# A limit on the loads under way in the second part of a stream: SP waits for an earlier load to land before it issues the next

## What was changed

`ALL_LOADS` lists every load in the order of issue, and `size_of` gives its columns (one column of 128 partitions is 512 bytes). `landed_before` counts back from a load until the columns of it and of those before it pass `limit_at`; SP then waits for the landing of the load at which they passed. Up to piece 22 the limit is the whole ring (16,384 columns), from piece 23 on it is 3328 columns (1.7 MB; `X_TO` is 19). With pieces of 1024 columns, three are on their way at most. The three direct loads fall under the same limit, and don't wait for one another.

```diff
@@ -111,6 +111,36 @@
 RAW_NEEDS = {load: AT[RINGED[over]] + 1 if over >= 0 else 0 for load, over in zip(RINGED, RAW_OVER)}
 HEAD_PLACE, HEAD_OVER = around([columns(i) for i in range(len(PIECES))], HEAD_COLUMNS)
 REST_PLACE, REST_OVER = around([columns(i) for i in range(len(PIECES))], REST_COLUMNS)
+
+
+
+def limit_at(i):
+    return RAW_COLUMNS if i < X_TO + 4 else 3328
+
+
+def size_of(load):
+    what, n = load
+    if what == "own":
+        return OWN_SIZES[n] * F
+    return LATE_SIZES[n] * F if what == "late" else columns(n)
+
+
+ALL_LOADS = LOADS + [("direct", n) for n in range(len(DIRECTS))]
+ALL_SIZES = [size_of(load) for load in LOADS] + [blocks * P for _, _, blocks in DIRECTS]
+
+
+def landed_before(at):
+    what, n = ALL_LOADS[at]
+    limit = limit_at(len(PIECES) if what == "direct" else max(m for w, m in ALL_LOADS[:at + 1] if w == "adj") if at else 0)
+    on_their_way = ALL_SIZES[at]
+    for before in range(at - 1, -1, -1):
+        on_their_way += ALL_SIZES[before]
+        if on_their_way > limit:
+            return ALL_LOADS[before]
+    return None
+
+
+LANDED_BEFORE = {ALL_LOADS[at]: landed_before(at) for at in range(len(ALL_LOADS))}
 
 
 RESIDUAL_AT, LAY_AT = 9, 11
@@ -248,6 +278,9 @@
                 if load in RAW_NEEDS and RAW_NEEDS[load]:
 
                     sp.wait_ge(rest_ready, RAW_NEEDS[load])
+                if LANDED_BEFORE[load]:
+
+                    sp.wait_ge(landed[LANDED_BEFORE[load]], 16)
                 if what == "own":
                     source = x_own[:, own_columns(n)]
                 elif what == "late":
@@ -258,6 +291,10 @@
                 if load == ("adj", H_BEFORE - 1):
                     sp.dma_start(residual[:, :], h).then_inc(h_landed, 16)
             for n, (_, _, blocks) in enumerate(DIRECTS):
+                before = LANDED_BEFORE["direct", n]
+                if before and before[0] != "direct":
+
+                    sp.wait_ge(landed[before], 16)
                 source = adj[DIRECT_ENDS[n] - P * P * blocks:DIRECT_ENDS[n]].rearrange("(p w) -> p w", p=P)
                 sp.dma_start(direct[n][:, :], source).then_inc(direct_landed[n], 16)
             for u in range(2):
```

## The computation

```python
def reference(x, adj, h):
    ALPHA = 0.1
    y = (1.0 - ALPHA) * (adj @ x) + ALPHA * h
    return _layernorm(x + y, axis=-1)      # over the 128 columns, eps 1e-5
```

## Baseline

| What | Value |
|---|---|
| Time, median of 3 runs | 135.32 us (134.74 to 136.97) |
| Time of the profiled execution | 135.15 us |
| Its span on the slowest core (131.5 to 133.4 us over the cores) | 133.4 us |
| Busy: PE, DVE, ACT | 104.6, 89.8, 75.8 us |
| Moved by the DMA engines, mean rate | 38.88 MB, 292 GB/s |
| Chain that ended last: DMA, PE, ACT, DVE | 54%, 17%, 12%, 9% |

### Profiler output for the unedited kernel

How to read it: one execution, slowest core, us unless ns; L and a number is a source line. 1 busy time by engine, 2 the same in 40 slices (tenths; PEclk the granted TensorE clock), 3 DMA queues, 4 the chain that set the end, 5 groups by cost and what they waited for, 6 DMA issues and landing times.

```text
span 133.4 us, 1357 instructions; the slowest of 8 cores (131.5 to 133.4 us)
## 1 busy us (share of the span) xinstructions
PE 104.6 (78%) x488; PEld 84.1 (63%) x488; DVE 89.8 (67%) x90; ACT 75.8 (57%) x69; POOL 1.1 (1%) x9
## 2 busy tenths in 40 slices
PE   0058679579375999898849878999999899979860
PEld 0035558367154788575537656888887699969860
DVE  0233638377165999496947488958976678988862
ACT  4162555480629485666465747395757657788321
POOL 3000000000000000000000000000000000000000
PEclk9999999977997799999986999999999999999999
DMA  3999999999999999999999999999999999993011
GB/s 88 166 318 253 305 349 346 339 330 346 301 365 335 324 328 326 343 325 327 348 348 323 317 349 351 316 315 348 337 333 334 319 306 326 342 319 133 3 44 39
DMA packets 8790, 38.88 MB, mean 292 GB/s; under 512 B 976, under 2 KB 1744, under 8 KB 6608
## 3 DMA queue, kind: packets, MB, share of 16 engines
q1 hardware_dynamic: 8784, 38.80, 89.6%
HBM read 38.27 MB, written 0.52 MB: 291 GB/s over the span
## 4 chain that ended last, share of the span: by engine, by line
DMA 54%; PE 17%; ACT 12%; DVE 9%; issue 4%; SPq 2%; DVEq 0%; ACTq 0%
DMA raw<-adj 54%; PE acc L483 15%; ACT head L335 11%; DVE rest L428 6%; SPq L257 2%; PE rows L534 1%; ACT normed L310 1%; DVE stats L365 1%; DVE rstd L399 0%; DVE std L394 0%; DVE ratio L389 0%; DVE mean_var L370 0%; ACT normed L345 0%; PE tail L483 0%; DVE centered L446 0%
## 5 line engine op out<-in xcount | busy, mean ns | idle before, releaser
L428 DVE TENSOR_TENSOR rest<-raw,head 128x1024 fp32r<-128x1024 f32 (+4 forms) x48 | 77.4, 1634 | 34.3 <-ACT head L335 27.0
L335 ACT CAST head<-raw 128x1024 fp32r<-128x1024 f32 (+4 forms) x48 | 65.4, 1380 | 44.3 <-DMA raw<-adj 30.4
L483 PE MATMUL acc<-head 128*128 128x512 f32 x56 | 18.0, 449 | 12.2 <-ACT head L335 12.2
L483 PEld LDWEIGHTS acc<-head 128*128 128x128 f32 x56 | 10.8, 205 | 17.5 <-ACT head L335 15.8
L483 PE MATMUL acc<-head,rest 128*128 128x512 f32 x56 | 18.8, 420 | 0.0
L483 PE MATMUL acc<-rest,head 128*128 128x512 f32 x56 | 18.2, 408 | 0.0
L483 PE MATMUL acc<-head,own_head 128*128 128x512 f32 x16 | 7.3, 545 | 10.6 <-ACT head L335 10.6
L483 PE MATMUL tail<-head,late_head 128*128 128x256 f32 x52 | 13.7, 295 | 1.2 <-ACT head L335 1.1
L483 PEld LDWEIGHTS acc<-head,rest 128*128 128x128 f32 x56 | 11.7, 209 | 2.7
L483 PE MATMUL tail<-head,late_rest 128*128 128x256 f32 x52 | 13.1, 283 | 0.0
L483 PEld LDWEIGHTS acc<-rest,head 128*128 128x128 f32 x56 | 11.3, 201 | 2.6
(11 more groups left out here) (55 smaller groups left out, 56.1 us busy)
## 6 DMA issues: line engine op xcount, KB each, us to landing
raw<-adj SPq DMA_DIRECT2D x14, 1152.0 KB, 19.3
raw<-adj SPq DMA_DIRECT2D x28, 512.0 KB, 19.3
raw<-adj SPq DMA_DIRECT2D x3, 1024.0 KB, 14.1
raw<-x_late SPq DMA_DIRECT2D x3, 512.0 KB, 18.2
own<-x_own SPq DMA_DIRECT2D x2, 256.0 KB, 7.4
residual<-h SPq DMA_DIRECT2D x1, 512.0 KB, 23.4
last_x<-x_late SPq DMA_DIRECT2D x1, 256.0 KB, 21.5
raw<-adj SPq DMA_DIRECT2D x1, 256.0 KB, 18.4
```

The source lines that it names most:

```text
L335: nc.scalar.copy(head_of(load), raw_of(load)).then_inc(head_ready, 1)
L428: nc.vector.tensor_tensor(rest_of(load), raw_of(load), head_of(load).bitcast(fp32), ALU.subtract).then_inc(rest_ready, 1)
L483: last = nc.tensor.matmul(bank, x_part(i, first + j), ring[:, at + cols.start:at + cols.stop], start=opens, stop=closes and ends)
```

## Forecast, written ahead of the run

The prediction took the transfers to bound the kernel where the change acts. About -0.7 us from pieces landing sooner plus some 0.3 us of lost rate gave 134.9 us, with a range of 132.8 to 137.6 us.

## On the chip

The kernel now needs 4.9% more time.

The change makes the kernel slower: 141.5 us (median of 4 runs, 141.28 to 142.44) against 135.18 us of the kernel before, run beside it. The medians differ by 6.3 us. The ratio is 1.0492, with a 95% interval of 1.0427 to 1.0558; one run of the kernel before, at 136.97 us, was in a slower state of the chip and is left out of it.

The account below looks back on a forecast made before the run.

Parts of the forecast that it names:

- The danger: Limited stretch: leading DMA engines idle at every landing, rate falls 10% over 38 us, 139 us; slower by over 2%: 0.16.
- the slack: Limited stretch: a new issue reaches the DMA engines with about 1 us in hand; rate holds or loses up to 3% (1.1 us).
- The 3.2 us: When the oldest of three pieces lands, two are left: 1.05 MB, or 3.2 us at 330 GB/s.
- The 2.3 us: Time of a 128 KB store from issue to landing, taken to show a new issue arrives before the engines run dry.
- the 1 us of the prediction: Time in hand when a new issue reaches the DMA engines in the limited stretch, about 1 us.
- The gain that was hoped for: Stream's end: engines can't run far ahead, each piece lands up to 1 us sooner; perhaps 0.7 us reaches the end.

## Looking back

### Why the prediction was wrong

The prediction was 134.9 us, "no change that matters", with 132.8 to 137.6 as the range; measured were 141.5 us, 4.9% above the kernel before (4.3 to 5.6%).

**The main cause.** With three 512 KB pieces on their way the 16 DMA engines no longer stream at the full rate: 274 GB/s instead of 319 over pieces 24 to 44, 1.92 us a piece instead of 1.64. About half of that is time in which engines that are ahead of the others have run dry, as their busy share shows (0.91 instead of 0.98). From the landing of piece 22 to that of piece 44 this took 42.8 us in place of 36.4 (medians of the cores), which is all of the 6.3 us that were lost. That it is the depth and not the new waits was shown by moving the limit alone: with six pieces on their way and waits at the same places the kernel took 133.39 us, 1.0007 times the kernel before (0.9985 to 1.003); with four 134.77 us, 1.0123 times (1.0062 to 1.0184); with one piece up to piece 32 and two from there on 163.27 us.

**What was right.** The transfers bound the kernel in this stretch, as the flat rate and ACT's waits for landings in the profile before had it. SP's answer to a landing costs next to nothing: the chain of the kernel after shows 0.02 us of SP between a landing and the next issue. The danger was named as well, leading engines that idle at every landing, with 10% of the rate and 139 us; it was 14%. It was held for unlikely.

**The step that failed** was the slack, taken as one number for all 16 DMA engines. The prediction reckoned that two pieces, 3.2 us of work, are left when the oldest of three lands, and that a new issue reaches the engines within the 2.3 us that a 128 KB store takes from issue to landing. So about 1 us was in hand, and the rate was to hold or to lose up to 3%. Both numbers were off, in opposite directions, and the engines are not even.

- The 3.2 us count two whole pieces as left. A piece has landed when the slowest of 16 engines is done, and by then the others have worked on. In the trace of the kernel after, some 173 of the two pieces' 256 packets are unfinished when SP issues, 0.71 MB or 2.1 us at 330 GB/s. The newest piece on its way when SP issues is done on its first engine 1.9 to 2.6 us later and on the median engine 2.5 to 3.1 us later (medians of the cores), not 3.2. The Trainium skill, "DMA: Bandwidth & Descriptors", section "Why a DMA increments its semaphore by 16 and not by 1", says that the engines of a DMA finish independently and only the full count means landed; the trace agrees, with 1.60 us between the first engine and the last.
- The 2.3 us were those of a small store, landing included. What counts is when the new piece's first packets start: with a lone piece, 0.9 to 1.1 us after the issue on the first engine, 1.1 to 1.4 us on the median one, 1.4 to 1.9 us on the last (medians of the cores). Its landing comes after 3.12 us on the first engine and after 3.60 us in all. The Trainium skill, the same page, section "Anatomy of one DMA — SWDGE (gpsimd) path", gives about 2.0 us fixed plus the bytes at 436 GB/s for the path issued by GpSimd; by that estimate 512 KB take 3.2 us, and the 3.60 us measured here, issued by SP, are somewhat more.

On average, then, some 0.7 to 1.0 us were in hand after all (2.1 less 1.1 to 1.4, an estimate). That this is near the 1 us of the prediction is luck: two errors cancel. But it is an average. The first engine of the median piece is done some 1.6 to 2.2 us after the issue (1.9 to 2.6 us less the 0.33 us from the last packet to its landing), and the new piece may reach an engine only after 1.4 to 1.9 us. So the engine that is ahead is just fed, an estimate, and in the more uneven pieces engines stand idle. With four pieces on their way the engines are 1.74 us apart, but a whole piece more is queued; the busy share was 0.99, and the kernel lost 1.2%. Latency alone, with even engines, would have given the full rate with three (3.60 / 3 is 1.20 us a piece, below 1.60).

The trace splits the 0.28 us lost per piece about in half: idle time grew from 0.03 to 0.17 us a piece, and the mean 4 KB packet went from 199 to 218 ns. Part of the second half follows from the first. Packets that start right where another ends can be put down to one engine, though not without error; by this working the packets that an engine began after standing idle took 377 to 618 ns in the kernel after, and the others 201 to 217 (means of the cores, from 88 to 120 us). That makes some 10 of the 19 ns, an estimate. Why the rest of a packet's time grows with three pieces on their way is open.

**The gain that was hoped for** was 0.7 us, from engines that don't run apart. They do run less apart: the first and the last engine are 1.60 us apart instead of 4.04. On the slowest core of each profile the end also comes 8.1 us after the last load's landing instead of 9.9 us, but that the spread did this is not shown: with four pieces on their way, and 1.74 us between the engines, it came 10.5 us after. Pieces didn't land sooner either; the last landing was 8.0 us later (131.5 us instead of 123.5). And with six on their way, where the spread is down to 2.91 us at the full rate, the time was that of the kernel before: the spread had cost nothing that could be won here.

### What to carry to other kernels

When a stream of loads is limited, the bytes on their way must keep the DMA engine that is furthest ahead in work until the next load reaches it, and the limit lets that load go only when the slowest engine is done. An average over the engines hides this. Here 3.1 MB per core held the full rate with 8 cores loading, 2.1 MB lost 1.2% of the time and 1.6 MB 4.9%. Read the slack from the landings of the single DMA engines: the first one to finish runs dry first, while the wait is for the last. A deep queue, even one whose loads take 19 us to land, is no fault in itself: here, with the buffer there for it, it cost nothing against six pieces on their way.

### What the runs showed of the hardware

- The 16 DMA engines drift apart in a deep queue: 4.04 us between the first and the last engine's landing of one piece, without loss of rate (319 GB/s). With one piece at a time they are 0.48 us apart.
- With one 512 KB load at a time a piece takes 3.70 us, and the engines' packets fill 48% of it; the other 1.9 us a piece are latency.
- After SP's issue of a lone 512 KB load the first packet starts 0.9 to 1.1 us later on the first engine, 1.1 to 1.4 us later on the median one and 1.4 to 1.9 us later on the last; an engine's first packet then took 381 to 567 ns, its others 168 to 184 (means of the cores).
- The mean 4 KB packet was slowest, 218 ns, at three pieces on their way, and 198 to 202 ns both with one piece and with six or more. About half of the difference is packets that an engine begins after standing idle, an estimate; the rest is open.
